# Two of eight shared-expert units moved behind the routed experts, with the gate folded into the shared down weights

### What does this kernel compute?

```python
def _shared_mlp(x, sh_gate, sh_up, sh_down):
    return jax.nn.silu(x @ sh_gate) * (x @ sh_up) @ sh_down
...
buf = jnp.zeros((E, CAP, H), x.dtype).at[flat_e, p].add(x[rows] * valid[:, None])
g = jnp.einsum('ech,ehi->eci', buf, w_gate)
u = jnp.einsum('ech,ehi->eci', buf, w_up)
y = jnp.einsum('eci,eih->ech', jax.nn.silu(g) * u, w_down)
y_tok = y[flat_e, p] * (topk_w.reshape(-1) * valid)[:, None]
moe_out = jnp.zeros((n, H), x.dtype).at[rows].add(y_tok)
...
out = moe_out + _shared_mlp(x, sh_gate, sh_up, sh_down)
...
x = x + gb * _L0_ffn_ref(h, ...)
```

### Which lines change?

Six shared units (FRONT) stay ahead of the experts, and two are run as units LAST and LAST + 1 behind them. The down weights of the shared expert are multiplied by the gate row, once for each of the two batch entries, and then split; so the output of a shared unit is added to `xres` straight from PSUM. The first shared output stands earlier among the routing steps. The load of `gb` moves ahead. The buffers in SBUF are placed anew: the first accumulator lies in two halves, one over the shared weights that are no longer needed and one over the experts' weights, and the second half is loaded only when these have been split. The order of VectorE's last work is new. In all semaphore counts of the experts NSH becomes FRONT; of these only some are shown.

```diff
+FRONT = 6
+LAST = FRONT + E
...
+        gb = sb(moe, "gb", [P, B, D])
         fin_a = ExitStack()
-        acc_a = sb(fin_a, "acc_a", [P, NF, TPF, D])
+        acc_a0 = sb(fin_a, "acc_a0", [P, NF // 2, TPF, D])
         fin_a.close()
...
+        sh_gated = sh_gu[:, :, :].rearrange("p c n -> p (c n)")[:, 0:2 * D].rearrange("p (a n) -> p a n", n=D)
...
+        acc_a1 = sb(fin_a, "acc_a1", [P, NF // 2, TPF, D])
+        fin_a.close()
+        e_gu = [sb(moe, f"e_gu{p}", [P, KC, 2 * EI]) for p in range(2)]
+        e_d = [sb(moe, f"e_d{p}", [IA, 2, D]) for p in range(2)]
...
                 if t == CT * (CLOSE - 1):
                     sp.wait_ge(s_mm, pieces_before(NT))
+                    sp.wait_ge(s_sc, 2 * steps_before(CLOSE))
+                    for b in range(B):
+                        sp.dma_start(gb[:, b, :], rows_dram[b, 3 * D:4 * D].unsqueeze(0).to_broadcast([P, D])).then_inc(s_gb, 16)
...
+            for n in range(FRONT, NSH):
+                sp.wait_ge(s_T, n + E)
+                load_shared(n, n + E)
             sp.wait_ge(s_added[0], 16 * HALVES * adds_before(E, 0))
             for c in range(NF):
-                sp.dma_start(acc_a[:, c, :, :], av[0][:, TPF * c:TPF * c + TPF, :]).then_inc(s_acc_a[c], 16)
+                if c == NF // 2:
+                    sp.wait_ge(s_gul, E)
+                    sp.wait_ge(s_dl, E)
+                sp.dma_start(first_part(c), av[0][:, TPF * c:TPF * c + TPF, :]).then_inc(s_acc_a[c], 16)
...
             def gather(e):
-                r = (e + NSH) % RING
-                pool.wait_ge(s_xd, e + NSH - RING + 1)
+                r = (e + FRONT) % RING
+                pool.wait_ge(s_xd, e + FRONT - RING + 1)
...
-            def shared_down_hi():
-                act.activation(sh_d_hi[0:IA, 0, :], sh_d[:, 0, :], ACT.Copy)
-                act.activation(sh_d_hi[0:IB, 1, :], sh_d[0:IB, 1, :], ACT.Copy).then_inc(s_shh, 1)
+            def shared_down_hi(b):
+                act.wait_ge(s_shg, b + 1)
+                act.activation(sh_d_hi[b][0:IA, 0, :], sh_gated[0:IA, 0, :], ACT.Copy)
+                act.activation(sh_d_hi[b][0:IB, 1, :], sh_gated[0:IB, 1, :], ACT.Copy).then_inc(s_shh, 1)
...
             down_hi(E - 1, 1, E // 2)
-            gates(E + NSH - 1, 1)
-            hidden_hi(E + NSH - 1, 1)
             for p in range(2):
+                step(E - 2 + p + FRONT, p)
                 weighted(E - 2 + p, p)
+            gates(LAST + 1, 1)
+            hidden_hi(LAST + 1, 1)
...
-            pe.wait_ge(s_shl, 1)
+            pe.wait_ge(s_shl, B)
...
-            up(NSH - 1, 1, sh_gu_hi, sh_gu_lo)
-            turn_rows(NSH, NSH % RING, s_eg, 1)
-            down(NSH - 2, 0, sh_d_hi, sh_d_lo)
+            pe.wait_ge(s_found, NT)
+            up(FRONT - 1, 1, sh_gu_hi, sh_gu_lo)
+            turn_rows(FRONT, FRONT % RING, s_eg, 1)
+            down(FRONT - 2, 0, sh_d_hi[B - 1], sh_d_lo[B - 1])
...
             expert_up(E - 1, 1)
+            turn_rows(LAST, LAST % RING, s_xg, FRONT // RING + 1)
+            expert_down(E - 2, 0)
+            up(LAST, 0, sh_gu_hi, sh_gu_lo)
+            turn_rows(LAST + 1, (LAST + 1) % RING, s_xg, FRONT // RING + 1)
+            expert_down(E - 1, 1)
+            up(LAST + 1, 1, sh_gu_hi, sh_gu_lo)
             for p in range(2):
-                expert_down(E - 2 + p, p)
+                down(LAST + p, p, sh_d_hi[B - 1], sh_d_lo[B - 1])
...
+            def shared_gated(b):
+                if b == 0:
+                    dve.wait_ge(s_gb, 16 * B)
+                dve.drain()
+                dve.tensor_tensor(sh_gated[0:IA, 0, :], sh_d[:, 0, :], gb[0:IA, b, :], ALU.mult)
+                dve.tensor_tensor(sh_gated[0:IB, 1, :], sh_d[0:IB, 1, :], gb[0:IB, b, :], ALU.mult).then_inc(s_shg, 1)
...
-            def shared_out(n, p, b):
-                dve.wait_ge(s_gb, 16 * B)
-                dve.wait_ge(s_dn, n + 3)
+            def shared_out(n, at):
+                dve.wait_ge(s_dn, at + 3)
                 for h, done in enumerate((s_ya, s_yd)):
-                    dve.tensor_tensor(y[p][:, h, :], ps[:, 6 + h, :], b, ALU.mult).then_inc(done, 1)
-                dve.drain()
-                for h in range(HALVES):
                     xt = xtile(n * HALVES + h)
-                    dve.tensor_tensor(xt, xt, y[p][:, h, :], ALU.add)
+                    dve.tensor_tensor(xt, xt, ps[:, 6 + h, :], ALU.add).then_inc(done, 1)
                 dve.drain()
...
             step(0, 0)
-            for n in range(10, ROUTED):
+            for n in range(10, 18):
                 route(4, n)
-            shared_out(0, 0, gb[:, 0, :])
+            shared_out(0, 0)
+            for n in range(18, ROUTED):
+                route(4, n)
...
             down_lo(E - 1, 1)
-            hidden(E + NSH - 1, 1)
-            hidden_lo(E + NSH - 1, 1)
+            step(LAST - 2, 0)
             weighted(E - 2, 0)
-            add_gated(0, s_acc_a, acc_a)
+            add_gated(0, s_acc_a, first_part(0))
+            step(LAST - 1, 1)
             weighted(E - 1, 1)
-            for c in range(1, NF):
-                add_gated(c, s_acc_a, acc_a)
+            add_gated(1, s_acc_a, first_part(1))
+            add_gated(2, s_acc_a, first_part(2))
+            hidden(LAST + 1, 1)
+            hidden_lo(LAST + 1, 1)
+            shared_out(FRONT, LAST)
+            add_gated(3, s_acc_a, first_part(3))
+            add_gated(4, s_acc_a, first_part(4))
+            shared_out(FRONT + 1, LAST + 1)
+            for c in range(5, NF):
+                add_gated(c, s_acc_a, first_part(c))
             dve.drain()
             for c in range(NF):
-                add_gated(c, s_acc_b, acc_b).then_inc(s_fin, 1)
+                add_gated(c, s_acc_b, second_part(c)).then_inc(s_fin, 1)
```

More of the change, by code:

```diff
@@ L195, in build_program @@
         sh_d = sb(moe, "sh_d", [IA, 2, D])
+        sh_d_hi, sh_d_lo = [None] * B, [None] * B
+        sh_d_hi[0] = sb(moe, "sh_d_hi0", [P, 2, D], f32r)
+        sh_d_lo[0] = sb(moe, "sh_d_lo0", [IA, D], f32r)
+        sh_end = sb(moe, "sh_end", [P, NF // 2 * TPF * D - KC * 2 * EI - 5 * D])
         sh_gu_hi = sb(moe, "sh_gu_hi", [P, KC, 2 * EI], f32r)
         sh_gu_lo = sb(moe, "sh_gu_lo", [P, KC, 2 * EI], f32r)
[L198 to L204, removed]
+        sh_d_hi[1] = sb(moe, "sh_d_hi1", [P, 2, D], f32r)
+        sh_d_lo[1] = sb(moe, "sh_d_lo1", [IA, D], f32r)
+        sh_gated = sh_gu[:, :, :].rearrange("p c n -> p (c n)")[:, 0:2 * D].rearrange("p (a n) -> p a n", n=D)
         xg = [sb(moe, f"xg{r}", [P, HALVES, D + E]) for r in range(RING)]
@@ L214, in build_program @@
         hid_lo = [sb(moe, f"hid_lo{p}", [P, 2, CAP], f32r) for p in range(2)]
-        gb = sb(moe, "gb", [P, B, D])
-        y = [sb(moe, f"y{p}", [P, HALVES, D]) for p in range(2)]
+        fin_a = ExitStack()
+        acc_a1 = sb(fin_a, "acc_a1", [P, NF // 2, TPF, D])
+        fin_a.close()
         e_gu = [sb(moe, f"e_gu{p}", [P, KC, 2 * EI]) for p in range(2)]
         e_d = [sb(moe, f"e_d{p}", [IA, 2, D]) for p in range(2)]
+        y = [sb(moe, f"y{p}", [P, HALVES, D]) for p in range(2)]
+        fin_b = ExitStack()
+        acc_b = sb(fin_b, "acc_b", [P, NF, TPF, D])
+        fin_b.close()
         e_gu_hi = [sb(moe, f"e_gu_hi{p}", [P, KC, 2 * EI], f32r) for p in range(2)]
@@ L287, in build_program @@
             "T", "xa", "xd", "gu", "act", "hidden", "hh", "hid", "dn", "ya", "yd"))
-        s_guh, s_gul, s_dh, s_dl, s_shh, s_shl = (sem("s_" + n) for n in (
-            "guh", "gul", "dh", "dl", "shh", "shl"))
+        s_guh, s_gul, s_dh, s_dl, s_shh, s_shl, s_shg = (sem("s_" + n) for n in (
+            "guh", "gul", "dh", "dl", "shh", "shl", "shg"))
         s_fin = sem("s_fin")
@@ L306, in adds_before, with first_part, second_part @@
             return sum(accumulator(k) == a for k in range(e))
+        def first_part(c):
+            return (acc_a0, acc_a1)[c // (NF // 2)][:, c % (NF // 2), :, :]
+        def second_part(c):
+            return acc_b[:, c, :, :]
         def xtile(t):
@@ L538, in _, with load_shared @@
                              zeros[:, 0:D].unsqueeze(1).to_broadcast([P, (NTOK + EXTRA) // P, D])).then_inc(s_init, 16)
-            def load_shared(n):
+            def load_shared(n, at):
                 for p in range(2):
@@ L543, in load_shared @@
                 for h in range(HALVES):
-                    sp.dma_start(xg[n % RING][:, h, 0:D], h2_dram[n * CAP + h * P:n * CAP + (h + 1) * P, 0:D])\
-                      .then_inc(s_xg[n % RING], 16)
+                    sp.dma_start(xg[at % RING][:, h, 0:D], h2_dram[n * CAP + h * P:n * CAP + (h + 1) * P, 0:D])\
+                      .then_inc(s_xg[at % RING], 16)
             for t in range(CT * CLOSE):
@@ L553, in _ @@
                     for n in range(RING):
-                        load_shared(n)
+                        load_shared(n, n)
                 sp.wait_ge(s_h2, t + 1)
@@ L571, in _ @@
             sp.wait_ge(s_sc, 2 * steps_before(NCHUNK))
```

(99 more changed lines are left out.)

### Where does the old version spend its time?

The page is one execution under the profiler, slowest core; times in us unless marked ns, Lnnn a source line. Parts: engine busy times, 40 slices in busy tenths (PEclk is TensorE's granted clock), DMA queues, the critical chain, the costliest instruction groups (busy, mean ns, idle before and its releaser), DMA issues.

```text
span 1259.9 us, 25456 instructions
## 1 busy us (share of the span) xinstructions
PE 1144.4 (91%) x8828; PEld 871.4 (69%) x8828; DVE 989.6 (79%) x1903; ACT 753.9 (60%) x1497; POOL 494.4 (39%) x375
## 2 busy tenths in 40 slices
PE   8989999999998888999887999999999999999940
PEld 4545556555565555655556989999999999999930
DVE  4678776766548888675577798888999999999877
ACT  3456555556665435555744367787787778777720
POOL 1123201120122212001100127888777877877740
PEclk9999999999999989999998999999999999999975
DMA  9570000000000000011023249999999999999978
GB/s 349 178 278 1 1 18 2 9 10 2 22 2 9 10 13 10 1 36 68 22 55 120 55 149 278 288 297 299 307 297 295 303 294 300 298 299 296 294 183 282
DMA packets 77166, 189.93 MB, mean 151 GB/s; under 512 B 11496, under 2 KB 12136, under 8 KB 76832
## 3 DMA queue, kind: packets, MB, share of 16 engines
q1 hardware_dynamic: 44256, 112.01, 26.2%
q0 software_dynamic: 28672, 71.32, 23.4%
q10 hardware_dynamic: 4160, 5.58, 1.2%
HBM read 136.36 MB, written 52.51 MB: 150 GB/s over the span
## 4 chain that ended last, share of the span: by engine, by line
PE 69%; DVE 15%; DVEq 4%; issue 4%; DMA 3%; ACT 3%; POOL 1%; POOLq 0%; SPq 0%; ACTq 0%
PE ps L1269 20%; PE ps L1308 11%; PE ps L1088 8%; PE ps L1118 4%; PE ps L1255 4%; PE ps L1073 4%; PE ps L1006 4%; PE ps L1038 4%; DVE nmax L1511 3%; DMA acc_dram<-y,slots 2%; PE ps L1058 2%; PE ps L978 1%; DMA wq<-in_wq_t 1%; PE ps L1136 1%; PE ps L1105 1%
## 5 line engine op out<-in xcount | busy, mean ns | idle before, releaser
L680 POOL DMA_INDIRECT acc_dram<-y,slots x128 | 249.4, 1948 | 80.1 <-issue 47.9
L1511 DVE TENSOR_REDUCE nmax<-ps 128x1 f32<-128x512 f32 (+3 forms) x304 | 191.3, 656 | 92.9 <-PE ps L1042 50.8
L789 ACT ACTIVATE probs<-ps 128x512 f32<-128x512 f32 (+1 forms) x320 | 159.3, 554 | 86.5 <-PE ps L1073 85.4
L631 POOL TENSOR_SCALAR_AFFINE_SELECT probs<-probs 128x512 f32<-128x512 f32 x64 | 44.4, 695 | 378.3 <-ACT probs L789 378.2
L665 POOL DMA_INDIRECT xg<-h_dram,slots x128 | 129.4, 1011 | 107.6 <-DVE slots L1702 49.2
L1038 PE MATMUL ps<-kpad,qpT 128*128 128x512 f32 (+3 forms) x384 | 147.6, 452 | 14.7 <-DVE nmax L1511 12.6
L1269 PE MATMUL ps<-x_hi,e_gu_hi 128*112 128x256 f32 (+1 forms) x768 | 120.2, 279 | 0.0
L1269 PE MATMUL ps<-x_hi,e_gu_lo 128*112 128x256 f32 (+1 forms) x768 | 119.6, 278 | 0.0
L1073 PE MATMUL ps<-qT,kT 98*128 98x512 f32 (+1 forms) x320 | 114.8, 437 | 5.0 <-ACT probs L789 4.8
L1269 PE MATMUL ps<-x_lo,e_gu_hi 128*112 128x256 f32 (+1 forms) x768 | 110.3, 279 | 1.7 <-DVE x_lo L1713 1.3
L1713 DVE TENSOR_TENSOR e_gu_lo<-e_gu,e_gu_hi 128x1408 fp32r<-128x1408 f32 x64 | 103.9, 1624 | 10.0 <-issue 5.1
(11 more groups left out here) (222 smaller groups left out, 2354.6 us busy)
## 6 DMA issues: line engine op xcount, KB each, us to landing
e_gu<-in_gate_up SPq DMA_DIRECT2D x64, 704.0 KB
e_d<-in_w_down SPq DMA_DIRECT2D x64, 224.0 KB
acc_dram<-h SPq DMA_DIRECT2D x2, 4608.0 KB, 25.8
e_d<-in_w_down SPq DMA_DIRECT2D x64, 128.0 KB
wmod_b<-in_wmod SPq DMA_DIRECT2D x2, 2048.0 KB, 21.8
xg<-h_dram SPq DMA_DIRECT2D x16, 256.0 KB, 3.6
acc_a<-acc_dram SPq DMA_DIRECT2D x8, 512.0 KB, 11.5
acc_b<-acc_dram SPq DMA_DIRECT2D x8, 512.0 KB, 7.7
```

The costliest lines, as they stand in the source:

```text
L680: pool.indirect_dma_start(out=acc_dram[a], out_offset=bass.IndirectOffsetOnAxis(ap=slots[:, at:at + 1], axis=0), in_=y[e % 2][:, h, :], in ...
L789: act.activation(probs[:, n % PROBS, 2 * pr:2 * pr + 2, off:CW], unit_bank(2 * n + pr)[:, :, off:CW], ACT.Exp).then_inc(s_exp, 1)
L1511: dve.tensor_reduce(nmax[:, 1 if lo else 0, first:first + heads], max_view(n, heads, hi - lo), AX.X, ALU.max, negate=True).then_inc(s_max, 1)
```

### How fast was the old version?

| | |
|---|---|
| median of three runs | 1261.78 us |
| profiled execution, its own time | 1261.77 us |
| span of its profile | 1259.9 us |
| TensorE matmul busy | 1144.4 us, 91% |
| VectorE busy | 989.6 us, 79% |
| ScalarE busy | 753.9 us, 60% |
| GpSimd busy | 494.4 us, 39% |
| chain that ended last, by engine | PE 69%, DVE 15%, DVE queue 4%, issue 4%, DMA 3%, ACT 3% |

### What was predicted before the run?

TensorE bounds the routed stage, then a tail of scatter-adds, reload and VectorE pairs. VectorE free at about 1225.5 plus 22.8 us gave a 1248.3 us span; front shifts nearly cancel. Predicted 1250.5 us, range 1245 to 1257.

### Did it help?

The edit hardly moved the run time (-0.45%).

The changed kernel takes 1256.69 us (median of five runs, 1254.69 to 1258.82) against 1261.78 us before (five runs here, 1261.17 to 1263.72); the ratio is 0.9955, with a 95% interval of 0.9939 to 0.9971.

The account below looks back on a forecast made before the run.

Parts of the forecast that it names:

- two shared-expert units of 7.37 us: Tail behind the experts: two units run inside TensorE's idle time, moving the last scatter-add 14.7 us earlier.
- hole in front of the first expert: After unit 5: the first expert's rows are wanted while their second gather has yet to land, costing 2 to 3 us.
- the last scatter-add would land 14.7 us earlier: Tail: the last scatter-add comes 14.7 us earlier, so the second accumulator's reload goes out near 1218.6 instead of 1233.3.
- VectorE would be 3 us behind the reloaded data: Tail: VectorE is free at about 1225.5, 3 us after the second accumulator's reloaded data arrive at 1222.4.
- the shifts in front would nearly cancel: Ahead of the experts: about 3 us gained against a 2 to 3 us hole and perhaps 0.5 us of VectorE work.
- The earlier first shared output: Before the end of routing: TensorE's 5.6 us wait shrinks, as the output stands earlier at half the VectorE time; about 3 us.
- The gating and second split of the down weights: Earlier on VectorE: the extra gating and splitting of down weights may cost 0.5 us.
- VectorE's pile-up of splits and slots: First experts: weight splits meet unfinished slots on VectorE, TensorE stalls some 15 us, 1265 us; chance of slower 0.06.

### Why was the prediction right in direction, and where its sum failed?

The change makes the kernel 5.1 us faster by medians, ratio 0.9955 (0.9939 to 0.9971); 11.3 us were forecast, with a range of 1245 to 1257 us that holds the measured 1256.69. That it does, by 0.3 us, is partly luck: a gain of some 3.4 us in front that the sum did not contain made up for part of what its other terms lost.

The main cause of the gain is the one forecast: two shared-expert units of 7.37 us fill time that TensorE had spent idle behind the last expert. With all units left in front and the rest of the change kept, the kernel took 1261.69 us, ratio 0.9987. With the move, the stretch from the last unit's transposes on TensorE to the end shrank from 62.6 to 53.1 us. The main cause of the gain's smallness is that the move opens a hole in front of the first expert, which costs about 6 us where 2 to 3 were forecast, and overloads VectorE behind the last, which costs about 4 us where 3 were forecast.

The steps one by one:

- That the last scatter-add would land 14.7 us earlier, and the reload of the second accumulator with it: it was 6.9 us. Of the difference, 6.7 us lie in front of the tail: in the profiled executions the last unit's transposes came 6.7 us later than before, 2.4 us of that from attention code that the change doesn't touch, which differs as much between other executions, and 4.3 us from the change. About 1 us lies in the serial scatter-adds.
- That VectorE would be 3 us behind the reloaded data: the mechanism was right, the size was 4.0 us in the trace, since the last expert's weighting came only 6.2 us earlier and the reload 6.9, while the 23.5 us of work behind the weighting were as forecast (23.4). With the gate's multiplications of the first accumulator left out, VectorE waited for the data, the tail fell to 47.1 us and the time to 1252.63 us, ratio 0.9915. Some 2 us of that shorter tail came from scatter-adds that landed sooner in that execution. So about 4 us of the two units' 14.7 us stay with VectorE.
- That the shifts in front would nearly cancel: this is the step that failed. They cost 4.3 us: 2.4 us more at the end of the attention, 1.2 us less in the first shared units, 3.1 us more from the transposes of the last shared unit in front (unit 5) to those of the last unit. Three of the terms were mis-sized and two were missing.
  - The hole before the first expert was put at 2 to 3 us; it was about 6 with the slow TensorE behind it. With the first three experts' rows taken from a list known early, the wait vanished and the kernel took 1250.91 us, ratio 0.9900. The forecast allowed only for the gather's own landing. In the trace the reload of the third expert's weights was issued 0.6 us before the gather's instruction ended, because the unit order had also brought that forward, from 16 us behind the transposes of the seventh unit to 5.3 us ahead of them; the DMA engines were 97% busy, and the wait was 4.63 us. With that reload held back the wait was 2.72 us, within the forecast, and the time 1254.81 us (the time's interval overlaps that of the change, the wait in the trace is the firmer evidence).
  - Not in the sum: the slow TensorE behind the hole. With the 4.63 us of idle time its granted clock fell to a mean of 0.80 over 5.9 us, and the first expert's transposes took 1.94 us instead of 1.04; from them to the next unit's it was 8.82 us instead of 7.37, 1.4 us lost beside the wait. With the wait cut to 2.72 us by the later weights, the clock fell all the same, a little later, and that stretch was 8.97 us; so this part of the hole stayed.
  - The earlier first shared output was to give 3 us; the stretch of the first shared units became 1.2 us shorter. The 5.64 us wait for that output went, but a 4.0 us wait for the hidden values of a later unit came in its place, since VectorE still had the rest of the routing to do ahead of them. The forecast removed one wait and did not ask which would come next on the same engine.
  - The gating and second split of the down weights was put at 0.5 us; it was 2.4 us in the last 52 us of the attention, between two maskings on GpSimd. Without the gating that stretch had its old length, 51.7 us, and 1.6 us of the difference were left at the transposes of unit 5. The forecast counted VectorE's instructions; the cost came from ScalarE, which waited 2.42 us for a product of VectorE with exponentials queued behind. Whether all of it reaches the end is open: the kernel without the gating took 1256.20 us, not distinguishable from the change.
  - Not in the sum at all: small waits of TensorE at the first experts went. With no unit moved but the fold kept, the stretch from the transposes of unit 5 to those of the last unit was 3.4 us shorter than before; that the shorter shared outputs on VectorE did it is possible, but no run separates it.
- That VectorE's pile-up of splits and slots would stall TensorE by some 15 us at the first experts, the way to a slower kernel: it did not come. Between 700 and 760 us TensorE's longest wait for VectorE was 0.2 us in the changed kernel, and 0.3 us with the first three experts' rows known early.

With the hole and VectorE's excess both taken away, at the price of other rows for three experts and an ungated first sum, the kernel took 1246.85 us, ratio 0.9867. That is below the forecast, since the forecast had counted 2 to 3 us of the hole and 3 us of VectorE's excess itself; of the 6.2 us by which the gain fell short, the hole is the largest part, some 3 to 4 us.

The Trainium skill, page "DMA: Bandwidth & Descriptors", section "Latency and other measured facts", says that the access latency of HBM rises with its load and that a lighter load makes a DMA's fixed cost smaller. The traces agree in direction: 2.65 us from the end of the first expert's second gather instruction to its transposes with the weights held back, 4.65 us with them in flight. They do not separate that latency from the queueing of the packets themselves.

### What carries over to other kernels?

Work moved from the front of a pipeline into an idle tail pays only as far as the front could spare it: look for what the moved work had been hiding, here a chain from the last routing result over a gather to the first expert, and cost the transfer with the other transfers that the new order starts beside it. An idle TensorE in the tail is not an idle tail; add up what the engine that ends last, here VectorE, has to do between its last input and its next one. When a wait is taken away by moving an instruction ahead, follow the same engine's queue to the next consumer before counting the whole wait as gained.

### What did the runs show of the hardware?

- The code of the attention that no change here touches took 589.9, 592.3, 593.5, 590.4, 591.1, 591.5, 591.9 and 596.3 us up to a masking on GpSimd near its end, in the profiled executions of the eight kernels; between the kernel before and the changed one the difference begins between 154 and 168 us. So differences of 2 us between two traces have to be read within a stretch, not from the start.
- After an idle time of 4.63 us the transposes of one unit took 1.94 us; after one of 2.72 us they took 1.06 us, nearly as in a full stream (1.04 us), but the matmuls behind them were slow (a pair took 1.06 us instead of 0.63). The mean granted clock over 5.9 us was 0.80 and 0.75, and the two cost nearly the same behind the wait: 8.82 and 8.97 us to the next unit's transposes instead of 7.37.
- The landing of a gather of the same size stretched from 2.65 to 4.65 us with a 704 KB weight load in flight (329 GB/s and the DMA engines 97% busy, as a mean over 5.9 us). The gathers of the next expert were issued behind it in both cases, so those two microseconds are the weight load's.
